# A fused decoder layer on eight cores: TensorE started on products of zeros, constants written as immediates, scale tables interleaved, and a new order of work on every engine

### What is the reference?

```
n = layernorm(x)
Q, K = n WQ', n WK';  ranks = (Q V_b) cumsum(K W_b) + ... ;  z = cumsum(n)/counts
x = x + ((ranks U') / counts) WO'                        # causal mixing, 64 ranks
h = layernorm(x);  r = rmsnorm(h);  pool = [r, ctx]      # ctx: 77 context rows
x = x + (1 - a) h + a softmax(mask(q k')) pool           # a = sigmoid(h gate_w' + gate_b)
m = layernorm(x)
x = x + fp4(silu(fp4(m) fp4(w_gate)') (fp4(m) fp4(w_up)')) fp4(w_down)'
```

### What was edited?

Four things at once.

- **Start of TensorE.** POOL's first constant is now a 128 x 128 bf16 tile of zeros, and TensorE begins with 17 products of it (`keep_warm(17)`) in place of 6 of the identity.
- **Constants.** The tile `consts` goes, with its six memsets and the semaphore `c_cols`. Every VectorE operation that read it gets the number itself.
- **Tables.** `w_scales` and `x_scales` are laid out with the column of the table innermost: neighbours of one row are now 4 or 3 words apart. Operations on a row step by that.
- **Orders.** The lists of calls of POOL, ACT, PE and DVE are written in another order. No call is added or lost.

```diff
-        consts = sb("consts", [P, 6])
-        c_eps, c_rms, c_rms_eps, c_sixth, c_tie, c_floor = (consts[:, i:i + 1] for i in range(6))
+        zeros16 = sb("zeros16", [P, P], BF16)
-        w_scales = sb("w_scales", [P, 4, W_ALL // QBLOCK])
+        w_scales = sb("w_scales", [P, W_ALL // QBLOCK, 4])
-        x_scales = sb("x_scales", [P, PAIRS, 3, XB])
+        x_scales = sb("x_scales", [P, PAIRS, XB, 3])
...
+            after(g.memset(zeros16[:], 0.0))
+            g.sem_inc(c_zeros, 1)
...
-                pe.wait_ge(c_ident16, 1)
+                pe.wait_ge(c_zeros, 1)
                 for _ in range(n):
-                    mm(ps[:, 3, :]..., ident16[:], ident16[:]..., start=True, stop=True)
+                    mm(ps[:, 3, :]..., zeros16[:], zeros16[:]..., start=True, stop=True)
...
-                v.tensor_scalar(powers_in[:, p, 0, :], mv2[:, c, 1], c_rms, c_rms_eps, ALU.mult, ALU.add)
-                v.tensor_scalar(powers_in[:, p, 1, :], mv2[:, c, 1], c_eps, None, ALU.add)
+                v.tensor_scalar(powers_in[:, p, 0, :], mv2[:, c, 1], 1.0 + RMS_EPS, LN_EPS * RMS_EPS, ALU.mult, ALU.add)
+                v.tensor_scalar(powers_in[:, p, 1, :], mv2[:, c, 1], LN_EPS, None, ALU.add)
...
-                v.tensor_scalar(joint_scales(2, j), joint_scales(0, j), c_tie, c_floor, ALU.mult, ALU.max)
+                v.tensor_scalar(joint_scales(2, j), joint_scales(0, j), TIE_DOWN / FP4_TOP, SCALE_FLOOR, ALU.mult, ALU.max)
```

More of the change, by code:

```diff
@@ L538, in _ @@
             w_scale(10)
+            rstd3_slot(0)
             w_scale(11)
+            w_add(5)
+            w_subtract(5)
             w_add(6)
             w_add(7)
+            w_rescaled(5)
             w_subtract(6)
-            rstd3_slot(0)
+            x_add(0)
             w_subtract(7)
+            x_subtract(0)
+            x_rescaled(0)
             w_rescaled(6)
@@ L551, in _ @@
             w_add(11)
-            x_add(0)
-            x_subtract(0)
-            x_rescaled(0)
+            rstd3_slot(2)
+            w_subtract(8)
+            x_add(1)
             w_rescaled(8)
-            w_subtract(9)
-            rstd3_slot(1)
-            w_rescaled(9)
-            w_subtract(10)
-            w_rescaled(10)
-            w_subtract(11)
-            w_rescaled(11)
-            x_add(1)
             x_subtract(1)
-            rstd3_slot(2)
             x_rescaled(1)
@@ L575, in _ @@
             x_rescaled(3)
+            h_add(0, 0)
+            h_subtract(0, 0)
+            w_rescaled(11)
             h_add(1, 0)
@@ L1157, in _ @@
             gate(1)
+            logits(0)
             turn_nrm(2)
-            logits(0)
+            logits(1)
             turn_nrm(3)
```

458 lines of the change are left out of this document (223 added, 235 removed).

### What did one profiled run look like?

One profiled execution on the slowest core, in us unless ns is written; L12 is line 12 of the kernel. 1 busy time (PEld: TensorE's weight loads), 2 busy tenths in 40 slices (PEclk: granted clock), 3 DMA queues, 4 the chain that ended last, 5 costly groups with the idle time before them and its releaser, 6 DMA issues.

```text
span 127.7 us, 1655 instructions; the slowest of 8 cores (124.7 to 127.7 us)
## 1 busy us (share of the span) xinstructions
PE 110.0 (86%) x430; PEld 71.4 (56%) x430; DVE 91.8 (72%) x258; ACT 61.4 (48%) x131; POOL 78.2 (61%) x119
## 2 busy tenths in 40 slices
PE   3429997999969929986499999999989998999991
PEld 1024994542263718863387666784854544867680
DVE  0343651989999999999934695559599699979511
ACT  4004344274040069263969685765343829674410
POOL 5504200459992599488966799778724496982600
PEclk9975569999999999999869999999999999999999
DMA  3899999300000000000000000000000000010111
GB/s 64 174 342 252 305 338 331 157 4 0 0 5 0 0 3 0 0 0 0 3 3 5 0 0 0 0 0 0 0 0 0 5 0 0 0 44 0 41 41 41
DMA packets 3494, 6.89 MB, mean 54 GB/s; under 512 B 718, under 2 KB 2075, under 8 KB 3358
## 3 DMA queue, kind: packets, MB, share of 16 engines
q1 hardware_dynamic: 3486, 6.80, 17.6%
HBM read 6.27 MB, written 0.52 MB: 53 GB/s over the span
## 4 chain that ended last, share of the span: by engine, by line
PE 43%; DVE 19%; POOL 11%; issue 10%; ACT 7%; DMA 5%; SPq 1%; DVEq 0%; POOLq 0%
PE ps L1035 6%; PE ps L1122 5%; DMA rkq<-rank_weights 5%; PE ps L921 4%; PE ps L1070 4%; PE ps L890 4%; PE ps L1094 3%; POOL powers L435 3%; PE ps L897 2%; PE ps L1057 2%; PE ps L993 2%; POOL V L441 2%; DVE sums L1266 2%; PE ps L881 2%; POOL raw L458 2%
## 5 line engine op out<-in xcount | busy, mean ns | idle before, releaser
L1094 PE MATMUL ps<-wgu,xqT 128*128 128x512 f32 (+1 forms) x48 | 20.3, 561 | 0.7 <-ACT xqT L594 0.7
L445 POOL TENSOR_TENSOR raw<-raw,w_scales 128x352 f32<-128x352 f32 (+1 forms) x12 | 9.4, 803 | 10.5 <-DVE w_scales L1417 10.5
L921 PE MATMUL ps<-nT,proj 128*128 128x512 f32 (+1 forms) x32 | 15.2, 604 | 0.7 <-ACT proj L594 0.7
L1094 PEld LDWEIGHTS ps<-wgu,xqT 128*128 128x128 f32 x48 | 8.6, 190 | 8.3 <-issue 5.7
L485 POOL TENSOR_TENSOR ht<-hy,h_rounder 128x256 f32<-128x256 f32 (+2 forms) x8 | 6.7, 852 | 7.4 <-ACT h_rounder L594 7.2
L1122 PE MATMUL ps<-wd,hqT 128*128 128x256 f32 x48 | 11.2, 379 | 0.0
L449 POOL TENSOR_TENSOR raw<-raw,w_rounder 128x352 f32<-128x352 f32 (+1 forms) x12 | 10.4, 886 | 0.9 <-ACT w_rounder L594 0.8
L453 POOL TENSOR_TENSOR raw<-raw,w_rounder 128x352 f32<-128x352 f32 (+1 forms) x12 | 10.4, 874 | 0.1
L458 POOL TENSOR_TENSOR raw<-raw,w_scales 128x352 f32<-128x352 f32 (+1 forms) x12 | 9.6, 813 | 0.2
L1122 PEld LDWEIGHTS ps<-wd,hqT 128*128 128x128 f32 x48 | 8.8, 190 | 1.5 <-issue 0.5
L921 PEld LDWEIGHTS ps<-nT,proj 128*128 128x128 f32 (+1 forms) x32 | 5.0, 176 | 8.1 <-issue 7.4
(11 more groups left out here) (150 smaller groups left out, 266.6 us busy)
## 6 DMA issues: line engine op xcount, KB each, us to landing
raw<-ffn_weights SPq DMA_DIRECT2D x2, 704.0 KB, 12.1
att_in<-attention_weights SPq DMA_DIRECT2D x1, 1024.0 KB, 10.8
raw<-ffn_weights SPq DMA_DIRECT2D x1, 768.0 KB, 14.7
X<-x_tiles SPq DMA_DIRECT2D x2, 256.0 KB, 4.8
wqk<-wk_wq SPq DMA_DIRECT2D x1, 512.0 KB, 6.3
X<-x_tiles SPq DMA_DIRECT2D x1, 512.0 KB, 7.8
y_tiles<-X SPq DMA_DIRECT2D x4, 128.0 KB, 1.7
winv_sb<-winv SPq DMA_DIRECT2D x1, 256.0 KB, 5.7
```

The costliest lines, as they stand in the source:

```text
L445: g.tensor_tensor(blocks(piece(q)), blocks(piece(q)), wide(piece_scales(3, q)), ALU.mult).then_inc(w_scaled, 1)
L921: last = mm(ps[0:m, 4 * h + t, :], proj[:, k, t * P:t * P + m], nT[:, k, half_cols(h)], start=(k == 0), stop=(k == KD - 1))
L1094: last = mm(ps[:, c, 0:2 * n].rearrange("p (t n) -> p t n", t=2), xqT[:, s, k, :], gate_up_w[:, :, k, lo:lo + n], start=(k == 0), stop=(k ...
```

### How fast was the old version?

| | |
|---|---|
| time, median of 3 runs (range) | 130.92 us (129.82 to 140.99) |
| the profiled execution | 129.51 us |
| its slowest core (core 2), first to last instruction | 127.7 us |
| spans of the eight cores | 124.7 to 127.7 us |
| busy on core 2: PE, DVE, POOL, ACT | 110.0, 91.8, 78.2, 61.4 us |
| mean granted TensorE clock: core 2, most other cores | 0.946, 0.986 |

### What did the forecast say?

VectorE was taken to bound 28.2 to 57.0 us and TensorE's chain from 62.34, after a slow-clock front; 129.5 - 4.4 - 1.3 - 2.3 - 0.85 + 1.0 + 1.4 + 0.4 = 123.5 us, range 119.5 to 128.5.

### What happened to the run time?

New time over old: 0.922, so faster.

The changed kernel takes 120.75 us, median of 4 runs (119.37 to 121.20), against 130.54 for the kernel before in the same call (129.82 to 140.99). The ratio is 0.922, interval 0.906 to 0.938: 8% faster. The forecast was 123.5, range 119.5 to 128.5. Some executions of every kernel here have the cores of a die at a lower clock and take up to 12% longer; they widen the ranges and medians, and the ratios leave them out. The profile is of the run of 121.20 us, 1.8 above its slowest core's span of 119.4, as before.

What follows compares the result with a forecast made beforehand.

Steps and rivals of the forecast that it cites:

- front: Start to first projection: 17 products of zeros keep TensorE's clock high, first projection at 15.4, 4.4 us sooner; bounds 0 to 5.
- middle: First projection to the third own tile's gates: fewer VectorE operations on the path 0.7, pointers gone 0.6, together 1.3 us saved.
- logits: Second own tile's logits moved into TensorE's waits for normalised tiles, just ahead of 62.34: 2.3 us saved, bounds 0 to 2.3.
- wait for weights: Ahead of `gate_up(0, 0)`: TensorE waits for the first weight, since GpSimd starts weights later; 1.0 us lost, between 0 and 3.7.
- tail: After `gate_up(0, 0)`: GpSimd's pieces 8 to 11, spread among activation steps, may delay activations; 1.4 us lost, between 0 and 6.
- other core: At the front: another core's small weights may land 0.3 us later than core 2's, with hand-overs 0.4 us lost.
- an order that does more than booked: Rival: GpSimd in time, clock up, tail and wait cost nothing; 120.2 us, 119 without port waits; 18%.
- a clock that isn't up: Rival: zeros don't raise the clock, or it falls between their end and 8.8; front gives nothing, 127.9 us; 9%.
- I book nothing for the interleaving: VectorE's scale tables: a stepped layout does not free operations from waiting out GpSimd's, so 0 us saved.
- the one pair ahead of the gates: VectorE's port waits beside GpSimd: were they to vanish, 4 us saved, of which this pair's 1.2 is on the path.
- Clock at 62.8: Core 2's 3.40 us at half clock after TensorE's wait: half the loss recovered, 0.85 us saved, bounds 0 and 1.7.
- GpSimd as the bound: Rival: GpSimd limits from first scaling to last subtraction; 109.8 us plus idle, 134.3 with old idle 24.5; full loss 7%, partial 11%.

Runs made afterwards that it cites:

- run 4: The change with 26 products of zeros in place of 17 and the spread of inverse counts moved behind the projection weights' second half: 119.15 us, ratio 0.911.
- Runs 1: The kernel before with only the change's front, 17 products of zeros in place of 6 of the identity: median 134.05 us, no gain can be told.
- run 2: The change with 6 products of zeros in place of 17: 122.16 us, ratio 0.938.
- run 3: The change with 24 products of zeros in place of 17: 120.76 us, ratio 0.920.
- run 6: Against run 5: load of tiles 2 and 3 moved behind first weights and columns, 18 zeros for 21, their turns later: 123.43 us, ratio 0.937.
- run 5: Against run 4: front waits shortened by earlier rstd groups, earlier ScalarE table load, later mixing bias and earlier turns: 118.31 us, ratio 0.906.
- run 7: The change with contiguous scale tables, pointer constants and their memsets put back; new order and 17 zeros kept: 122.45 us, ratio 0.938.
- run 8: The change with contiguous scale tables, immediates kept: 122.13 us, median of three runs.
- run 10: Run 9's kernel with VectorE's maximum of these logits also moved back, behind w_inverses(5): 124.14 us, ratio 0.941.
- run 11: The change with GpSimd's work on weight pieces 8 to 11 again ahead of the second tile's activation steps: 125.59 us, ratio 0.957.
- run 9: The change with the second own tile's logits put back behind values(0) on TensorE: 135.54 us.

### The prediction against the runs

Its terms in us, on core 2, which it was about, and on core 3, which kept its clock. The stretches are the prediction's: the start to the first projection, to the gate that was at 62.34, to `gate_up(0, 0)`, to the end.

| | predicted | core 2 | core 3 |
|---|---|---|---|
| front | -4.4 | -0.1 | -3.7 |
| middle | -1.3 | -4.2 | -4.9 |
| logits, clock, wait for weights | -2.3 -0.85 +1.0 | -2.3 | -0.6 |
| tail | +1.4 | -1.6 | -1.4 |
| other core | +0.4 | 0 | |
| sum | -6.05 | -8.3 | -10.7 |

That the sum is within the range is in part luck: the front missed by 4.3 us one way, the middle and the tail by 5.9 the other. Where the clock stayed up on every core (run 4), the time was 119.15 us, below the range. The rival of an order that does more than booked forecast 120.2, near the measured time, but with a clock that stays up; with that held, core 3's span and the 1.8 us around it make 117.0.

**Front.** "I take the clock as high from there" holds for the first products (1.16 us on every core) and fails behind them: on cores 2 and 6 it fell at 11.0 and 11.1. The prediction had asked only whether the clock is up when the first weights land. Its rival of a clock that isn't up has the right effect on the one core that sets the time, at a later place than it names. Runs 1 to 4 and 6 show the fall belongs to the front's own content. Nor did the prediction see that ScalarE's new first call puts its table load behind the columns (run 5).

**Middle.** The step mis-sized most, 4.2 to 4.9 us for 1.3. Of it, on core 3, the operands make 0.7 (the first projection to that gate is 39.0 us in run 7 and 38.3 in the change), near the 0.6 booked. The order made 4.1 on core 3. "I book nothing for the interleaving" holds within 0.3 us (run 8), and the 0.5 us that the prediction works out from the page's rule are not there: the rest is 0.3 us shorter with interleaved tables. `w_scales_of` beside a busy GpSimd still takes up to 0.90. But "of which the one pair ahead of the gates, 1.2, is on the path" is wrong: this function's operations ahead of that gate took 5.1 us before on core 3 and 2.1 now (2.4 in run 7, with the old operands), without overlap. The order puts fewer of them there, 8 in place of 11, and of these two are long (0.66 and 0.64) where six had been (0.69 to 0.90). The layout did not remove these waits, the order did. Nor did I book the low stretch of 3.4 us between 46 and 52 on the other seven cores: it stood behind TensorE's wait of 2.5 us for normalised tiles, which is 0.7 now. It held that gate back by 0.65 us at most (43.15 us from the first projection on core 3, 42.50 on core 2, which had no such stretch).

**The gate at 62.34.** The prediction calls it the third own tile's; the row is the last gate of the four, and in the change it is at 58.01 on core 2 and 53.73 on core 3 (forecast 56.6).

**Logits.** TensorE's work between this gate and `gate_up(0, 0)` fell from 22.02 to 19.88 us (core 3), so 2.1 of the 2.3 us did move. Their worth on the path is 1.5 (run 10).

**Clock at 62.8.** Gone wholly, so 1.7 on core 2 for 0.85 booked, nothing on the six cores that never had it.

**Wait for weights.** +1.0 was booked, and 1.6 us of idle time is there. It is not for weights: `w_rescaled(7)` ends at 76.86 on core 2, its turn at 77.8, and `gate_up(0, 0)` starts at 79.5 (forecast 77 to 79) behind the copy of the activations. The idle pieces are 0.7 for that copy, 0.6 for the queries', 0.3 for a probability's.

**Tail.** Wrong in sign. "They can also stand in front of an activation" is what the old place of the pieces does in the new lists (run 11, +5 us), not the new one.

**GpSimd as the bound.** It is idle for 6.2 us; 13.7 were in the forecast, 12 to 15 among its signs, and 24.5 in the rival's worst case. With 6.2 the rival's formula, 109.8 plus the idle time, gives 116.0, near the 117.0 of core 3; but a start, the work, the idle time and an end add up to the span whatever bounds the kernel, so this does not show that GpSimd does. What the rows do show is that its slack is nearly used up: from the end of `w_rescaled(7)` to `gate_up(0, 0)` it was 12.2 us on core 2 (73.9 to 86.1) and is 2.6 now (76.9 to 79.5).

### What carries over to other kernels?

Where each engine runs a strict list, an edit to one list is priced by who waits behind the waiting instruction on the other engines, so undoing one edit alone can cost several times what it is worth (10 to 12 us in run 9, 1.5 in run 10); judge lists as a set, and ask of each early step what stands behind it. Warm-up work is worth only what the slowest core keeps: look at the granted clock of all cores up to the first long stretch of work, not just at the first products. Then look for waits that share a queue with nothing they need, as a mask behind a late load, or a table load that a new first call has put behind a wait.

### What did the runs show of the hardware?

- The clock fell on some cores and not on others in the same execution of the same program, with spans 4.6 us apart. A core with two waits of 0.43 and 0.64 us and one-row products fell (run 3); one with a single wait of 1.69 us and without such products ahead did not (run 4); one with a wait of 4.15 us and without them fell (run 6). Products of zeros raise the clock: the first 6 take 2.74 us (run 2), 0.46 each, but 17 take 5.9 and 24 take 7.25 (core 3), and the first products behind 17 take 1.16 us where they take 2.08 behind six.
- An operation of VectorE on two numbers a partition took 895 ns beside GpSimd and 278 free (L1267). GpSimd's operations beside it take 0.81 to 0.85.
- A pointer to a constant in place of an immediate: an operation on 44 numbers took 279 to 306 ns with two pointers (run 7) and 160 to 185 with immediates, both contiguous. That is 0.12 us for two pointers, 0.06 each where I took 0.05; over the whole kernel they are worth 1.0 us (runs 7 and 8).
- ScalarE's first table load ran at 0.73 us where its list began with a normalisation (the kernel before) or a copy of one column of zeros (run 5), and at 8.5 to 9.3 us, behind the landing of the columns, where it began with `inner_copy` (the change). So the first call of the list decides where its 1.28 us lie.
